# One GpSimd queue: sorted-row scatters over eight slots, gathers every second slot, tile results first

### What does this kernel compute?

```python
h = _ln(_ln(x, pw_g[pathway_ids], pw_b[pathway_ids]), cp_g[compartment_ids], cp_b[compartment_ids])
t = _ln(x, tm_g[time_steps], tm_b[time_steps])
m, n, r = (x + a small MLP of each sequence's state)
s = _ln(x, ms_g[scale_type], ms_b[scale_type])
cat = concatenate([w[0]*h, w[1]*t, w[2]*m, w[3]*n, w[4]*r, w[5]*s])
y = _mlp_ln(cat, int_W1, int_b1, int_W2, int_b2, int_g, int_be)
top_w, top_i = top_k(softmax(y @ router_w.T), 2)     # 2 of 8 experts, weights made to sum to 1
h_e = silu(y @ w_gate[e].T) * (y @ w_up[e].T)
x = x + sum over the token's two experts of top_w * (h_e @ w_down[e].T)
```

### What does the change do?

Three things move in GpSimd's order; no other engine's program changes, and no operation is added or left out. The eight scatters of a block's sorted rows go out one in a slot over eight slots, not two in a slot over four; the last block of group 0 (b = 3) keeps two in a slot. The four gathers for the next block go out one in every second slot (+3, +5, +7, +9 of the block before), not two in a slot over two slots (+3, +4). Inside a slot a tile's result now stands first, and the sorted rows stand ahead of `pathway`.

```diff
-        def fetch(b, half):
+        def fetch(b, j):
             w.wait_ge(loaded["tok"], 16)
             if b > 0:
                 w.wait_ge(*pn_pool.at(b - 1, "shifted"))
-            for j in (2 * half, 2 * half + 1):
-                c = TILES * b + j
-                e.indirect_dma_start(pw[:, j, :], None, ins["pw"], bass.IndirectOffsetOnAxis(
-                    ap=tok_ids[:, c:c + 1].bitcast(U32), axis=0)).then_inc(pw_loaded[b], 16)
+            c = TILES * b + j
+            e.indirect_dma_start(pw[:, j, :], None, ins["pw"], bass.IndirectOffsetOnAxis(
+                ap=tok_ids[:, c:c + 1].bitcast(U32), axis=0)).then_inc(pw_loaded[b], 16)
...
-        def sort(b, j):
+        def sort(b, j, ks):
...
-            for k in range(2):
+            for k in ks:
                 e.indirect_dma_start(sorted_rows[b // GROUP], bass.IndirectOffsetOnAxis(
                     ap=pos[b % 2][:, k, j:j + 1], axis=0), yx[b % 2][:, j, k, :], None).then_inc(rows_written[b], 16)
...
-            if g == TABLES:
-                w.wait_ge(*outs_pe.at(NBLK - 1, "outs"))
-                fetch(0, 0)
-                fetch(0, 1)
-            cond_due(g, PN, pathway)
-            cond_due(g, CHOOSE, rows)
-            for j in range(TILES):
-                cond_due(g, SORT + j, lambda b: sort(b, j))
-            for half in range(2):
-                if g - PN - 1 - half in COND_AT[:-1]:
-                    fetch(COND_AT.index(g - PN - 1 - half) + 1, half)
             t = tile_at(g, 4)
             if t >= 0:
                 spread_results(t)
+            if g == TABLES:
+                w.wait_ge(*outs_pe.at(NBLK - 1, "outs"))
+                for j in range(TILES):
+                    fetch(0, j)
+            for b, first in enumerate(COND_AT):
+                k = g - first - SORT
+                if b == GROUP - 1 and 0 <= k < TILES:
+                    sort(b, k, (0, 1))
+                elif b != GROUP - 1 and 0 <= k < 2 * TILES:
+                    sort(b, k // 2, (k % 2,))
+            cond_due(g, PN, pathway)
+            cond_due(g, CHOOSE, rows)
+            for b, first in enumerate(COND_AT[:-1]):
+                k = g - first - PN - 1
+                if 0 <= k < 2 * TILES and k % 2 == 0:
+                    fetch(b + 1, k // 2)
```

### What did one profiled run look like?

One profiled execution on the slowest core, in us unless ns is written; L12 is line 12 of the kernel. 1 busy time (PEld: TensorE's weight loads), 2 busy tenths in 40 slices (PEclk: granted clock), 3 DMA queues, 4 the chain that ended last, 5 costly groups with the idle time before them and its releaser, 6 DMA issues.

```text
span 906.9 us, 13778 instructions
## 1 busy us (share of the span) xinstructions
PE 750.0 (83%) x3525; PEld 565.6 (62%) x3525; DVE 704.5 (78%) x1980; ACT 550.7 (61%) x1557; POOL 525.1 (58%) x474
## 2 busy tenths in 40 slices
PE   2113797999899999999899999988779998899991
PEld 1002574787678777777687677655445766787781
DVE  4797988889998998988969687775796686656763
ACT  4423344476777686775577686667765665466661
POOL 2454678495683964937646253845551765575551
PEclk9999999999999999999999999986787999799996
DMA  3399969990000000000010000150012212235325
GB/s 113 102 255 141 139 87 135 138 108 0 13 1 1 1 0 1 6 1 1 1 42 25 4 24 6 46 166 28 29 46 61 74 57 60 60 89 167 101 69 154
DMA packets 71552, 57.84 MB, mean 64 GB/s; under 512 B 5580, under 2 KB 65044, under 8 KB 71348
## 3 DMA queue, kind: packets, MB, share of 16 engines
q1 hardware_dynamic: 65396, 43.39, 28.0%
q0 software_dynamic: 6080, 13.58, 4.5%
HBM read 27.50 MB, written 29.44 MB: 63 GB/s over the span
## 4 chain that ended last, share of the span: by engine, by line
PE 49%; DVE 22%; POOL 11%; issue 8%; ACT 7%; DMA 2%; SPq 1%; DVEq 0%; POOLq 0%; ACTq 0%
POOL av_l L1971 7%; PE bank L551 5%; PE bank L633 5%; PE bank L634 5%; PE bank L640 4%; POOL zl_l L1977 3%; DVE z_l L1191 2%; PE bank L895 2%; PE bank L896 2%; ACT terms L1782 2%; PE bank L688 2%; PE bank L622 2%; PE bank L900 2%; PE bank L870 2%; PE bank L689 2%
## 5 line engine op out<-in xcount | busy, mean ns | idle before, releaser
L1977 POOL TENSOR_TENSOR zl_l<-z_l,zh_l 128x512 fp32r<-128x512 f32 x128 | 165.1, 1295 | 146.1 <-ACT zh_l L1732 145.9
L1782 ACT ACTIVATE terms<-bank,w_out_l 128x128 f32<-128x128 f32 x512 | 164.2, 499 | 88.3 <-PE bank L690 83.2
L1971 POOL TENSOR_TENSOR av_l<-sc_l,kd_l 128x512 f32<-128x512 f32 x124 | 150.5, 1239 | 41.4 <-ACT sc_l L1675 35.1
L633 PE MATMUL bank<-zh_l,wqkvhi_l 128*128 128x512 f32 x384 | 156.4, 407 | 1.7 <-ACT qT_l L1741 1.7
L634 PE MATMUL bank<-zh_l,wqkvlo_l 128*128 128x512 f32 x384 | 153.0, 399 | 0.0
L640 PE MATMUL bank<-zl_l,wqkvhi_l 128*128 128x512 f32 x384 | 113.6, 404 | 1.4 <-POOL zl_l L1977 1.4
L1191 DVE TENSOR_TENSOR z_l<-x0T_l,bank 128x512 f32<-128x512 f32 x128 | 87.0, 679 | 26.0 <-PE bank L622 22.7
L2031 POOL DMA_INDIRECT planes<-res_l,dest_l x78 | 75.9, 974 | 51.0 <-DVE dest_l L1510 28.6
L1732 ACT ACTIVATE zh_l<-z_l 128x512 fp32r<-128x512 f32 x128 | 85.3, 667 | 26.3 <-PE bank L640 20.1
L1067 DVE TENSOR_REDUCE osum_l<-av_l 128x32 f32<-128x512 f32 x128 | 83.1, 678 | 13.7 <-POOL av_l L1971 13.5
L633 PEld LDWEIGHTS bank<-zh_l,wqkvhi_l 128*128 128x128 f32 x384 | 73.5, 191 | 22.7 <-issue 7.0
(11 more groups left out here) (293 smaller groups left out, 1848.5 us busy)
## 6 DMA issues: line engine op xcount, KB each, us to landing
sorted<-zero_row SPq DMA_DIRECT2D x2, 8775.0 KB, 72.0
xs_l<-sorted SPq DMA_DIRECT2D x78, 65.0 KB, 1.8
parts_l<-planes SPq DMA_DIRECT2D x16, 256.0 KB, 4.0
w_raw<-in_w_ff SPq DMA_DIRECT2D x8, 384.0 KB, 5.9
qT_l<-in_w_qkv SPq DMA_DIRECT2D x12, 192.0 KB, 2.5
xT_l<-in_xT SPq DMA_DIRECT2D x8, 256.0 KB, 7.2
x<-in_x_tok SPq DMA_DIRECT2D x1, 2048.0 KB, 9.8
out<-x SPq DMA_DIRECT2D x8, 256.0 KB, 2.4
```

What stands on the lines that cost most here:

```text
L633: e.matmul(bank[i], wqkv[0][:, k, i, :], zh[n % RING], start=k == 0, stop=False)
L1782: e.activation(terms[four // 2][:, :, n % 8], ob[:, col(i)], ACT.Copy, bias=0.0, scale=w_out[b % 2][:, j, n:n + 1]).then_inc(*out_act.up(b ...
L1971: e.tensor_tensor(dst, p, v, ALU.mult).then_inc(*av_made.up(av_count(b, n)[0], "av"))
L1977: e.tensor_tensor(zl[n % RING], z[n % 3], zh[n % RING].bitcast(F32), ALU.subtract).then_inc(*z_split.up(n, "z"))
```

### How fast was the old version?

| what | value |
|---|---|
| time, median of 3 runs | 910.78 us (908.3 to 912.88) |
| profiled execution: its own time, span | 908.69 us, 906.9 us |
| TensorE matmul busy | 750.0 us (83%) |
| VectorE busy | 704.5 us (78%) |
| ScalarE busy | 550.7 us (61%) |
| GpSimd busy | 525.1 us (58%) |
| chain that ended last | PE 49%, DVE 22%, POOL 11%, issue 8%, ACT 7% |
| tile of sorted rows, issue to landing | 1.8 us median of 78 |

### Did it help?

Run time went up by 1.0%.

The changed kernel takes 922.22 us (median of 12 runs, 913.8 to 924.48) against 910.79 us before (12 runs): a ratio of 1.0103, 95% interval 1.0072 to 1.0134, or 9.4 us [6.6, 12.2] on 910.79. A ratio with its interval is that of the comparison, over fast runs alone (one run of 920.11 us, of the first experiment, is left out as slow), and need not be the quotient of two medians, which here is 1.0125, or 11.4 us. The profiled executions, 925.86 us after and 908.69 us before, stand further apart than the medians.

The account below looks back on a forecast made before the run. The prediction took TensorE to bound the kernel before and after; about -2.5 us of gain and +1.6 us of loss summed to -0.9 us, 909.9 us, between 904 and 916.

Parts of the forecast that it names:

- The mechanism: Turn to the second group of tiles: the last block's scatters end later, delaying the first tile load; total about +1.6 us.
- the slack: Turn to the second group: first tile lands at 806.4 us, TensorE turns it at 810.40, so 4.0 us to spare.
- the worst case: Late last scatters and later `pathway` each open TensorE gaps of 2 to 3 us; lower clock stretches tiles, 916 us.
- the prediction's landing at 806.4 us: Second group's first tile load, before the change: follows the last scatter at 804.58 us and lands 1.8 us later.
- The delay: Last block's eight scatters with seven results between: last starts 17.8 us after first, 5.1 us later, 1.1 over the slack.
- The gain of 2.5 us: TensorE's bank waits in slots 120 to 127 should go, 1.8 us, with perhaps 1 us from gather bursts.
- TensorE's waits of 1.25 and 0.55 us: Slots 120 to 127: waits for a bank VectorE has not freed, laid to GpSimd's late splits; 1.8 us should go.
- the bursts of gathers: Slots 105 to 114: spacing the gathers brings perhaps 1 us.
- the delay of this GpSimd step: Block 5's `pathway`, behind two more scatters and a gather (3.8 us), may cost another half microsecond of chain.

Follow-up runs that it names:

- the first experiment: The changed kernel with the second group's last block issuing its sorted rows two in a slot over four slots again: 915.88 us against 912.72, ratio 1.0026.

### Why was the prediction wrong?

The main cause of the 9.4 us is the turn to the second group of tiles. Tiles of sorted rows come in two groups. The eight scatters of sorted rows of the second group's last block, spread over eight slots with the scatter of a finished tile's result between each two, end later; SyncE may load no tile of the group before all of them have landed. TensorE waited 4.21 us for the first tile and then ran 6.0 us at a granted clock of 0.50. With that block alone put back to four slots, the ratio to the kernel before fell from 1.0103 to 1.0026 and the wait was gone: 7.0 us of 9.4, within some 4.3 us on either side by the intervals. The other way round, the kernel before with nothing but that block spread over eight slots took 915.53 us against 912.72 (ratio 1.0040, interval 1.0018 to 1.0063), with a wait of 2.59 us.

**The mechanism was named; the slack was mis-read.** The prediction said that the last scatter would come 5.1 us later, that 4.0 us of slack stood behind it, and that 1.1 us would be lost. The slack came from TensorE turning the first tile of the group at 810.40 us. That was the second tile. A tile is turned one slot ahead of its expert's matmuls: in the changed kernel's trace the turn that waited for the group's first load stands ahead of the last tile of the group before, and the same place in the trace of before, the 39th such turn from its end, is this:

```profile
808.74 0.30 PE L551 MATMUL bank<-const,xs_l 128*128 128x128 f32 x1
```

With the prediction's landing at 806.4 us the slack was 808.74 - 806.4 = 2.3 us. One slot of 1.7 us was the difference between nearly hidden and not.

**The delay was also too small.** The prediction took fifteen instructions 1.27 us apart, 17.8 us from the first to the last scatter; it was 19.35, against 12.63 before. A result put first waits for its tile, 1.77 and 0.50 us here, and everything behind it in the queue waits too. Where the scatter stood first in its slot, the same row of fifteen took 17.7 us. So the delay was 19.35 - 12.63 = 6.7 us, and slack and delay together give 4.4 us of wait, close to the 4.21 measured. The same sum for the kernel before with only that block spread, 17.68 - 12.63 - 2.3, gives 2.7 us, and 2.59 was measured. Whether the extra 1.7 us of delay also shows in the time is open: the changed kernel with the results last in their slot again took 918.2 us against 911.79 (ratio 1.0081, interval 1.0052 to 1.0110), which doesn't part from 1.0103.

**The clock stood only in the worst case.** The prediction priced the gap itself, 1.1 us, and left the clock to its way to slower, at 916 us. It took the clock to be low there already, at 0.77 to 0.89; ahead of the wait it was 1.00 over 15.4 us. The wait was followed at once by 0.50 granted, and two tiles took 2.8 us more than at full clock. 4.2 + 2.8 = 7.0 us is the wait and the half clock of the changed kernel's trace, 6.3 us more than the kernel before took for the same tiles, where the prediction had 1.1. The 7.0 us that came back when it was undone can't tell the two apart.

**The gain of 2.5 us did not come.** The prediction put TensorE's waits of 1.25 and 0.55 us in the last projections of the first layer down to GpSimd's splits (`zl`), late behind scatters and gathers, and added 1 us from the bursts of gathers. Over the same 24 slots TensorE waited for that bank 5.74 us in seven waits before, and 5.90 us in five after. The slots took 108.21 us before, 109.69 us in the changed kernel, whose clock was 0.72 for 6.0 us behind one of the waits, 108.24 us with the last block alone put back, and 107.39 us with `pathway` first in its slot besides. Where the bursts of gathers had stood, one wait shrank and another grew by about as much; the two before, and the same two after:

```profile
501.23 0.49 PE L622 MATMUL bank<-wT,sel_l 128*128 128x512 f32 x1 [1.47 <-DVE z_l L1191]
...
528.80 0.50 PE L622 MATMUL bank<-wT,sel_l 128*128 128x512 f32 x1 [0.27 <-DVE z_l L1191]
```

```profile
503.33 0.50 PE L622 MATMUL bank<-wT,sel_l 128*128 128x512 f32 x1 [0.18 <-DVE z_l L1191]
...
532.13 0.50 PE L622 MATMUL bank<-wT,sel_l 128*128 128x512 f32 x1 [1.51 <-DVE z_l L1191]
```

For the wait of 1.25 us, VectorE's timeline before, and GpSimd's, show that a split does stand behind it, but by way of a VectorE step:

```profile
566.60 0.16 DVE L1330 TENSOR_TENSOR rstd_l<-rstd_l 128x4 f32<-128x4 f32 x1
566.79 2.00 DVE L1333 SCALAR_TENSOR_TENSOR rstd_l<-rstd_l 128x4 f32<-128x4 f32 x1
568.82 0.16 DVE L1337 SCALAR_TENSOR_TENSOR rstd_l<-mean_var_l,rstd_l 128x4 f32<-128x4 f32 x1
...
569.30 0.67 DVE L1191 TENSOR_TENSOR z_l<-x0T_l,bank 128x512 f32<-128x512 f32 x1
```

```profile
567.45 1.31 POOL L1977 TENSOR_TENSOR zl_l<-z_l,zh_l 128x512 fp32r<-128x512 f32 x1
```

A step of 0.16 us lasts 2.00 us and ends 0.03 us after GpSimd's split; `z_l` stands behind it, and TensorE behind `z_l`. After the change the same pair meets at another step (VectorE's line, then GpSimd's), and TensorE waits 2.28 us:

```profile
571.18 1.88 DVE L1337 SCALAR_TENSOR_TENSOR rstd_l<-mean_var_l,rstd_l 128x4 f32<-128x4 f32 x1
...
571.76 1.27 POOL L1977 TENSOR_TENSOR zl_l<-z_l,zh_l 128x512 fp32r<-128x512 f32 x1
```

The Trainium skill, "SBUF — State Buffer", section "SBUF: two separate sides", says that VectorE and GpSimd share a port pair that one instruction holds to its end; the traces agree in when the long step ends, but no run varied it. The step also begins 0.66 us ahead of the split (566.79 against 567.45 us), and what holds it there is not shown. The change moved DMA issues and left every split in place.

**`pathway` was not the main cost.** The prediction gave the delay of this GpSimd step, which now stands behind a result and a scatter, half a microsecond. It did start 2.4 us late for one block, but with `pathway` first in its slot again and all else as changed, the kernel took 920.81 us (ratio 1.0123, interval 1.0086 to 1.0159): nothing came back that is clear of noise. With that and the last block both undone it took 911.8 us (ratio 1.0012, interval 0.9991 to 1.0033). What is left of the 9.4 us behind the 7.0, some 2.4 us, lies within the intervals and has no cause shown.

### What carries over to other kernels?

Spreading queue work evenly is right only for work that nobody awaits as a whole: where a reader waits for the last piece, the last piece's time counts, so the block before a hand-over goes out close together, as the change itself did for the first group and not for the second. Before moving such a piece, find the exact instruction that first uses it; count it from the far end of the trace, or by the one that waits, and not by the nearest row. And in a queue worked in order, an item that waits holds up what others need: here the scatters behind it ended 1.7 us later in the traces, though the times don't show what that cost.

### What did the runs show that was not expected?

- A wait of TensorE did not always cost it the clock. Behind 4.21 us the granted clock was 0.50 for 6.0 us, behind 2.59 us it was 0.57 for 2.9 us. Behind the 2.28 us before a projection in the changed kernel it was 0.72 over 6.0 us, and behind 2.29 us at the same place with the last block put back it was 1.00. The wait of 2.29 us, and the stretches behind the two waits (changed kernel first; the granted clock is the third figure from the end):

```profile
570.95 0.50 PE L622 MATMUL bank<-wT,sel_l 128*128 128x512 f32 x1 [2.29 <-DVE z_l L1191]
```

```profile
574.00:580.00 6.00, 5.90 (x23) 4.73 (x23) 5.62 (x21) 2.98 (x8) 2.86 (x4) 0.72 0.04 12
```

```profile
570.90:576.90 6.00, 5.95 (x28) 4.68 (x29) 5.55 (x23) 4.24 (x10) 3.57 (x5) 1.00 0.07 22
```

- Two traces part where their instructions are the same. Between 100 and 440 us no engine's program differs, yet TensorE's slots of the kernel after stood 0.3 us late at 249 us, 3.4 us late from 302 to 414 and 0.3 us late again at 439, in steps of about 1.6 us, with a granted clock of 0.96 against 1.00 in 280 to 320 us and of 1.00 against 0.91 in 400 to 440. The kernel before with only the last block's scatters spread, whose program is that of before up to those scatters, stood 4.6 us late at the last tile of group 0 (811.52 against 806.97 us). Two profiled executions can differ by 3 to 5 us for no reason in the code, so the 10.5 us of the changed kernel at that tile cannot be read as the cost of the edit.
